# A graph network's first pass: the wide one-hot of each tile made by ScalarE instead of VectorE

### What does this kernel compute?

```python
x = layernorm(x + L0(x));  x = layernorm(x + L1(x))      # x: 6250 x 256, 106250 edges, sorted by dst
# L0: h = segment_sum(x[src], dst) + x;  h1 = h @ W1 + b1 (1024 wide);  batch norm over the nodes, relu
#     out = relu(h1 @ W2 + b2)
# L1: three times: h = h @ W.T;  msg = h[src] * norm[:, None];  h = relu(segment_sum(msg, dst) + b)
```

### What was edited?

ScalarE makes `jhot`. With the column number in `iotaj` and the key of an edge in `keyt` it writes |key - column| into a scratch tile `apart` (two buffers, in the space of `us`, which pass 0 does not use otherwise), waits for that instruction, and writes relu(1 - |key - column|) into `jhot`. The early tiles of group k+1 stand behind the strips copy of group k, the late ones behind the hidden copies of group k. VectorE keeps `lohot`. TensorE's build waits for both.

```diff
+        apart = us[:, :, :, :].rearrange("p u h n -> p u (h n)").bitcast(BF16)[:, :, 0:(NB + NB % 2) * SPAN]
...
+            def key_hot(t):
+                at, j = t // TILES, t % TILES
+                wait(act, s_bm, t - TB + 1)
+                wait(act, s_jh, t - 1)
+                act.activation(apart[:, t % 2, :], iotaj, ACT.Abs, scale=-1.0, bias=keyt[:, at, j:j + 1]).then_inc(s_away, 1)
+                act.wait_ge(s_away, t + 1)
+                act.activation(jhot[:, t % TB, :], apart[:, t % 2, :], ACT.Relu, scale=-1.0, bias=ones[:, :]).then_inc(s_jh, 1)
...
                 keep_strips(0, k)
                 if k == 0:
                     act.wait_ge(s_kt, 2)
+                if k == 1:
+                    act.wait_ge(s_key, KEYS)
                 if k == 2:
                     flag = regular(act)
+                early_ones = EARLY_AT[k + 1] if k + 1 < NG else []
+                for t in early_ones:
+                    key_hot(t)
                 for c in AT0[k]:
                     keep_hidden(fast[0], c)
+                for t in LATE_AT[k + 1] if k + 1 < NG else []:
+                    key_hot(t)
...
             def build(t):
                 pe.wait_ge(s_oh, t + 1)
+                pe.wait_ge(s_jh, t + 1)
...
             def tile_hot(t):
                 at, j = t // TILES, t % TILES
                 wait(dve, s_bm, t - TB + 1)
-                dve.tensor_scalar(lohot[:, t % TB, :], iotal, lot[:, at, j:j + 1], None, ALU.is_equal)
-                dve.tensor_scalar(jhot[:, t % TB, :], iotaj, keyt[:, at, j:j + 1], None, ALU.is_equal).then_inc(s_oh, 1)
+                dve.tensor_scalar(lohot[:, t % TB, :], iotal, lot[:, at, j:j + 1], None, ALU.is_equal).then_inc(s_oh, 1)
```

More of the change, by code:

```diff
@@ L334, in gnn_kernel @@
         s_oh = sem("s_oh")
+        s_jh = sem("s_jh")
+        s_away = sem("s_away")
         s_bm = sem("s_bm")
```

### What did one profiled run look like?

The page is one execution under the profiler, slowest core; times in us unless marked ns, Lnnn a source line. Parts: engine busy times, 40 slices in busy tenths (PEclk is TensorE's granted clock), DMA queues, the critical chain, the costliest instruction groups (busy, mean ns, idle before and its releaser), DMA issues.

```text
span 3584.1 us, 44233 instructions
## 1 busy us (share of the span) xinstructions
PE 2577.1 (72%) x15784; PEld 1867.0 (52%) x15784; DVE 1426.5 (40%) x3556; ACT 944.0 (26%) x1512; POOL 2008.5 (56%) x2141
## 2 busy tenths in 40 slices
PE   2555655655655667986988887688898767888886
PEld 2343333343433445764666665466575545666564
DVE  5655655656555665750122232112131220314133
ACT  0110110110111113542433342234343323333331
POOL 5556556656556651015665665566566646666563
PEclk6677776777667768997999998899899888999996
DMA  3334334334334344985777786568687856777683
GB/s 112 100 124 140 113 115 133 115 127 137 113 125 129 117 130 137 339 294 155 251 262 226 240 298 226 179 207 265 206 277 233 286 175 190 244 232 256 195 282 105
DMA packets 360951, 680.17 MB, mean 190 GB/s; under 512 B 44051, under 2 KB 190441, under 8 KB 354827
## 3 DMA queue, kind: packets, MB, share of 16 engines
q0 software_dynamic: 102576, 295.31, 27.0%
q10 hardware_dynamic: 154688, 222.02, 18.8%
q1 hardware_dynamic: 103451, 159.81, 12.8%
HBM read 559.42 MB, written 117.51 MB: 189 GB/s over the span
## 4 chain that ended last, share of the span: by engine, by line
PE 45%; another core or an unknown queue 22%; issue 10%; DVE 10%; ACT 5%; DMA 4%; DVEq 1%; ACTq 0%; SPq 0%
PE ps L1074 23%; PE ps L938 7%; PE ps L976 5%; PE ps L920 3%; PE ps L986 3%; DMA xs<-in_x_dram 2%; ACT strips L679 2%; DVE vreg L1263 2%; ACT wide L792 2%; PE ps L950 1%; DMA hbuf<-parts_d 1%; DVE vreg L1250 1%; PE ps L963 1%; DVE ureg L1275 1%
## 5 line engine op out<-in xcount | busy, mean ns | idle before, releaser
L632 POOL DMA_INDIRECT ring<-table_d,idx x1236 | 1181.2, 956 | 797.7 <-issue 336.2
L1074 PE MATMUL ps<-wide,hbuf 128*128 128x512 f32 x4116 | 1097.6, 420 | 149.8 <-ACT wide L792 75.2
L632 POOL DMA_INDIRECT ring<-in_x_dram,idx x832 | 811.6, 975 | 536.9 <-issue 226.6
L1074 PEld LDWEIGHTS ps<-wide,hbuf 128*128 128x128 f32 x4116 | 796.8, 201 | 394.7 <-issue 143.5
L792 ACT CAST wide<-abuf 128x1024 fp32r<-128x1024 uint8 (+1 forms) x588 | 551.3, 940 | 804.3 <-PE ps L1074 392.6
L938 PE MATMUL ps<-place,strips 128*128 128x128 f32 x2068 | 385.0, 344 | 438.4 <-ACT counts L681 225.0
L938 PEld LDWEIGHTS ps<-place,strips 128*128 128x128 f32 x2068 | 338.7, 246 | 515.8 <-ACT counts L681 239.8
L1216 DVE TENSOR_TENSOR acc<-acc,ps 128x256 f32 x260 | 107.6, 414 | 966.0 <-PE ps L938 574.3
L679 ACT COPY strips<-ps 128x512 f32<-128x512 f32 x260 | 151.3, 582 | 1071.1 <-remote 812.7
L950 PE MATMUL ps<-vreg 128*128 128x300 bf16 x840 | 216.6, 376 | 296.9 <-DVE vreg L1263 216.4
L1263 DVE TENSOR_TENSOR vreg<-vreg,ps 128x600 f32 x420 | 330.5, 787 | 196.8 <-remote 144.7
(11 more groups left out here) (131 smaller groups left out, 1482.4 us busy)
## 6 DMA issues: line engine op xcount, KB each, us to landing
hbuf<-parts_d ACTq DMA_DIRECT2D x84, 1024.0 KB
hbuf<-parts_d ACTq DMA_DIRECT2D x84, 768.0 KB
abuf<-ad_d ACTq DMA_DIRECT2D x63, 896.0 KB
parts_d<-vreg SPq DMA_DIRECT2D x72, 512.0 KB, 7.0
h_d<-ureg SPq DMA_DIRECT2D x23, 1024.0 KB
ureg<-h_d POOLq DMA_DIRECT2D x23, 1024.0 KB, 8.1
ad_d<-vreg SPq DMA_DIRECT2D x28, 784.0 KB
ring<-table_d,idx POOLq DMA_INDIRECT x1236
```

The source lines that it names most:

```text
L632: pool.indirect_dma_start(out=ring[:, i % SLOTS, j, :], out_offset=None, in_=table[0:N, :], in_offset=at).then_inc(g["rows"][i % SLOTS], 16)
L1074: ins = pe.matmul(ps[:, 2 + 4 * q + h, 0:(n1 - 4 * q) * P].rearrange("p (s n) -> p s n", n=P), hbuf[:, bl, e * D + h * P:e * D + (h + 1) * P],
```

### How long did it take before?

| | before |
|---|---|
| median of 3 runs | 3592.97 us (3590.23 to 3594.15) |
| profiled execution | 3585.91 us, span 3584.1 us |
| busy over the span: TensorE, VectorE | 72%, 40% |
| busy over the span: ScalarE, GpSimd | 26%, 56% |
| 400 to 700 us (pass 0): TensorE, VectorE | 176.09, 179.37 us of 300 |
| 400 to 700 us (pass 0): ScalarE, GpSimd | 35.52, 179.68 us of 300 |

### What happened to the run time?

Slower: a run takes 1.8% more time than it did.

The kernel became slower: 3659.56 us median of 10 runs (3638.32 to 3679.95) against 3593.56 us (3585.53 to 3609.59) for the kernel before, a ratio of 1.0178, 95% interval 1.0148 to 1.0207. The profiled execution took 3661.53 us, 75.6 us more than that of before; the first pass's last strips copy starts at 1453.15 us in it, and at 1381.14 us before. So 72.0 of the 75.6 us are lost in pass 0.

The account below looks back on a forecast made before the run. In pass 0 GpSimd's gather was taken to pace most groups, and TensorE's work every fourth, retiring group. Relief of 23 us against 32 us of losses made it about 9 us slower: 3600 us, 8 in 10 between 3568 and 3645.

Parts of the forecast that it names:

- the loss behind the hidden copies: ScalarE's queue before the next strips copy: four or five late pairs lose 3 to 4 us in about 7 groups, 25 us.
- the relief: VectorE's one-hot work removed: about 13 us over 26 retiring groups, plus 10 us from shorter GpSimd issues, 23 us faster.
- the slack of 3.5 us: Group behind a retiring group: about 3.5 us before the next rows absorbs the delay of two or three late pairs.
- groups with two or three late pairs lose nothing: Strips copy behind two or three late pairs: the group's slack of about 3.5 us takes the delay, no loss.
- a pair costs 1.4 to 1.5 us of ScalarE: Two 600-column ScalarE instructions, about 0.65 us each: 1.4 to 1.5 us with the wait, 600 us for 420 pairs.
- tight waits on builds in other groups cost 5 to 10 us: Groups other than those with four or five late pairs: tight waits on builds add perhaps 5 to 10 us.

### Why was the prediction wrong?

The prediction was 3600 us with a range of 3568 to 3645, slower as the likeliest case; measured were 3659.56 us against 3593.56 us for the kernel before. The direction and the place of the loss were right. Two terms of the sum were mis-sized, the loss behind the hidden copies (25 us, measured 46) and the relief (23 us, measured none), and both errors were on the same side.

**Main cause.** ScalarE works through its queue in order, and the change puts two instructions for each late tile of the next group between the last copy of the hidden layer and the strips copy on which the sums of the next group wait. A pair, the two instructions of one wide one-hot, comes each 1.51 us. In the trace the sums behind four such pairs began after TensorE had stood 7.26 us, against 1.23 us before, and behind five after 8.8 us. It is the seven groups with four or five late tiles that pay: their intervals and those of the retiring groups ahead of them, from strips copy to strips copy, took 195.8 us before and 241.6 us after. With ScalarE running the same pairs in the same places for nobody, while VectorE made the one-hots, the kernel took 1.0210 (1.0149 to 1.0271) of the time of before, so it is the blocked queue and not the builds waiting for late one-hots. When VectorE made the wide one-hot for just the 30 late tiles of the seven groups, of 420 tiles in all, the kernel took 0.9996 (0.9972 to 1.0019) of the time of before, with the other 390 left to ScalarE.

**Step: in about seven groups with four or five late pairs 3 to 4 us are lost, 25 us together.** The number of groups was right, the loss was 6.5 us each (45.8 us over seven). What failed is the slack of 3.5 us, which the prediction gave to every group. The gather starts again when the strips are done, not when they are copied, and its next rows allow the next strips copy 11.25 us after the old one (689.96 to 701.21 us before). From a delayed copy the group's own work sets the interval: 8.3 us with two late tiles, 7.6 to 8.0 with three, 10.8 with four, 12.6 with five, as the intervals after the change show. The number of tiles isn't all of it. In each of the seven groups, and in none of the eleven, VectorE clears a new block ahead of the additions (1.39 us). The idle TensorE also lost its clock: the placed sums ran at a granted clock of 0.50 instead of 1.00 and took 2.08 us instead of 1.16, 0.9 us more in each of the seven groups. And in a group with five, ScalarE's six pairs for the group behind it ended only when the next strips had been done for 0.9 us (done at 446.21 us, copied at 447.11). So two pairs (2 x 1.51 = 3.0 us) and 8.3 us make 11.3 us, and nothing is lost; four make 6.0 + 10.8 = 16.8 us, 5.6 us too much; five make 7.6 + 12.6 = 20.2 us against 11.9 us before, 8.3 us too much. Five groups of the first kind and two of the other give 44.6 us, and the traces have 45.8 (single groups from 2.6 to 8.1). In the groups with two or three late tiles the slack was 3.0 to 3.7 us, as forecast; in those with four it was 0.5 us, and with five there was none.

**Step: groups with two or three late pairs lose nothing.** This held nearly. Their intervals and those of the retiring groups ahead of them took 321.0 us before, 330.7 after the change, and 331.9 in the kernel that makes the wide one-hot for six tiles only and has no pairs. With their pairs left on ScalarE and those of the seven groups taken away, the ratio was 0.9996. With three pairs (three of the eleven groups) the working above gives 4.5 + 7.7 = 12.2 us against 11.3, an estimate of 1 us lost in each.

**Step: a pair costs 1.4 to 1.5 us of ScalarE.** An instruction takes 787 to 795 ns, not the 650 ns that I drew from the copies; the second waits for the first, the next pair begins some 0.1 us before the second ends, and the pair comes each 1.51 us. So the instruction was undersized by 0.14 us, but the pair hardly. The Trainium skill, page "ScalarE: Activation LUTs", section "What ACT_TABLE_LOAD costs", gives an activation with a bias per partition as about 280 ns and 0.833 ns for each column, an estimate of 780 ns for 600 columns, and an overlap of 93 ns; this trace agrees with 787 to 795 ns and 0.1 us. The same page of the Trainium skill, section "Rules for kernel authors", advises VectorE and not ScalarE for relu, max, min, add and mul; here VectorE made this one-hot in 389 ns.

**Step: the relief of VectorE and GpSimd gives back 23 us.** This term was wrong. With the wide one-hot left out for 414 of the 420 tiles, and nothing put on ScalarE, the kernel took 1.0009 (0.9979 to 1.0039) of the time of before. I had valued a one-hot on VectorE's path at 0.3 us from one interval of 1.25 us; in another late phase of the kernel before the adds start at 791.48, 792.62, 793.76 and 794.92 us, 1.14 to 1.16 us apart, against 0.97 us after the change, so it was about half of that. And the seven retiring groups have no late tile themselves, since the late tiles stand in the group behind, so nothing could be gained there. GpSimd's issues did become shorter (975 to 966 ns), but it stood longer for the ring slots: 194.5 us of waits on the strips between 100 and 1400 us before, 216.4 us without the one-hot.

**Step: tight waits on builds in other groups cost 5 to 10 us.** Not borne out: with ScalarE making 390 of the 420 one-hots no time was lost, and with nobody waiting for its one-hots (ratio 1.0210) the loss was as large as with the change.

Two readings were slightly off, without effect: 25 groups retire a chunk, not 26, and ScalarE was busy 35.52 of 300 us, not 34.

The sum with measured terms is 46 us for the seven groups, 0 for the relief: 3640 us against 3659.56. The remaining 20 us are not placed. The profile of before was a quick one: its pass 0 (1323.7 us from first to last strips copy) is 19 us shorter than that of the kernel without the wide one-hot, whose timed runs do not differ from before, so differences of that size between two single profiles prove nothing. Two other runs bear on the rest and do not settle it. With the one-hots of the eleven groups given back to VectorE the ratio was 1.0108, 39 us, about what the seven groups alone explain. With the late pairs moved ahead of the hidden copies the seven groups took 194.3 us and lost nothing, yet the ratio was 1.0084, some 30 us; why is open.

### What carries over to other kernels?

Idle time of an engine is no room for new work unless the work stands where the engine waits: ask of each place in its queue what comes next behind it and who waits for that. An engine made to stand can also come back at a lower clock: here 7 us without work for TensorE were followed by matmuls at 0.50 instead of 1.00. Read the slack for each kind of group, as what sets the interval (here the gather) less the delayed copy and all work behind it, and not from one example. Put work taken from an engine that doesn't end the wait at nothing until a run without that work says otherwise; such a run is cheap and could have stood ahead of the change.

### What did the runs show of the hardware?

- An activation of 128x600 with 16-bit input and output and a bias per partition took 787 to 795 ns on ScalarE. The copies and casts cost as much for each column, but less for the instruction: copies from PSUM took 337 ns with 212 columns and 586 with 512, 0.83 ns for each column more, and casts from bytes 619 ns with 512 and 1047 with 1024, 0.84. At the same slope the activation stands about 0.13 us above the copy. The forecast of 0.65 us came from two copies of different kinds (416 ns with 256 columns from SBUF, 587 with 512 from PSUM) and left that fixed part out.
- 623 us more work on ScalarE did not slow the others' instructions: the additions to the block took 787 ns before and 791 ns after, the gathers' issues 975 and 963 ns.
- The gathers' issues on GpSimd took 975 and 978 ns (mean, 500 to 1300 us) in the two kernels where VectorE makes all the wide one-hots, and 963 to 968 ns in the six where it makes few or none. No kernel became faster by it.
- TensorE's granted clock fell from 1.00 (2.4 GHz) to 0.50 (1.2 GHz) behind an idle time of 7.26 us that followed 6.90 busy us of 7, and stood so at the placed sums of all seven groups. Eight matmuls of 128x128 on 128x128 in float32 then took 2.08 us instead of 1.16.
- The same kernel (before) had medians of 3593.56, 3600.73 and 3625.14 us in three sets of runs, nearly 0.9% apart; the last two sets ran on different chips. A difference below that is only seen beside runs of its own set.
